# A four-layer attention and convolution kernel on eight cores: wide maxima over 128 rows, filler products, an earlier projection

## The chip, the cores and the metric

One Trainium2 chip, all eight of its cores. Each core runs the same program on one image of a batch of eight and the cores don't talk to each other. The metric is the device time of the slowest core in microseconds (us), median of several runs. Engines are named as in the profile: PE is TensorE's matmul, PEld its weight load, DVE is VectorE, ACT is ScalarE, POOL is GpSimd, SP is SyncE, which here issues DMAs only.

## The reference, cut to what matters

Four layers follow one another on x of 64 channels and 4096 pixels for each image:

```
layer 0: xq = fake_quantise(x); q, k, v = 1x1 convolutions to 32 channels
         z  = softmax(q k^T) v;  out = fake_quantise(xq + 1x1 convolution of fake_quantise(z))
layer 1: similarity = exp(-|q_n - k_m|^2 / (2 sigma^2));  out = x + softmax(similarity) v
layer 2: two 3x3 convolutions with the signs of input and weights, biases and PReLU between
layer 3: f, g (8 channels), h (64);  out = x + 0.5 * h softmax(f g^T)
```

Layers 0 and 3 need the greatest score of each query ahead of its exponentials; layer 1 doesn't.

## The kernel before, in words

Every engine has a program of its own, and semaphores join them. Time is planned in slots: all engines loop over the same slots, and the layout functions at the top (`lay_out_start`, `lay_out_middle` and others) put tasks into them. PE does a task in its slot, ACT and POOL one slot later (`TASKS[slot - 1]`), DVE two slots later (`TASKS[slot - 2]`); within an engine all is in order, so a wait holds up all that is behind it.

Queries are worked in four blocks of 1024. The attention of a block takes 32 slots, one for each chunk of 128 keys: PE makes the scores (`score`, L1055), ACT the exponentials, and some slots later PE weighs the values (`weigh`, L1084 in layer 0, L1108 in layer 3), while DVE, POOL and an accumulating DMA add up denominators. Beside it the maxima of the next block are found: PE makes products (`maximum`, L1197), DVE reduces each (L1266).

Block 0 has no attention beside it, so its maxima stand alone on the path, and for it the kernel has a wide form, `wide_maximum` (L1159 to L1182), 32 times in layer 0 and 32 times in layer 3. A wide maximum covers 128 queries and 1024 keys as two halves of 512, with max(a, b) = a + relu(b - a):

- PE writes the product of the nearer half into the bank `first`, and into the bank `second` the difference of the two products, for which `negated` holds the queries with their sign turned. In layer 0 that is three products of 96 rows (L1177 to L1179: farther, nearer, negated), in layer 3 two of 64 rows (L1173, L1174), as layer 3's tiles hold both halves of keys in one.
- ACT (`find_excess`, L844) takes the relu of `second` into `sim`.
- DVE (`next_maximum`, L1261) adds it to `first` and reduces.

Banks go in rounds of three pairs (`pair_banks`): a pair is free again when ACT has read `second` (`excess_ready`) and DVE has read `first` (`max_taken`); `into` waits for both before the first of the products. One semaphore, `max_ready`, counts the last product; ACT and DVE both wait for it.

```
keys, qc = i // QCHUNKS, i % QCHUNKS
first, second = pair_banks(i)
into(first, second)
...
mm.then_inc(max_ready[L], 1)
reader[first] = (max_taken[L], i + 1)
reader[second] = (excess_ready[L], i + 1)
```

The start: PE makes 12 products of zeros (`warm`, L920), then `project` (L927) makes queries and keys of a 1024-pixel block as ACT's high part (`first_parts`, L765) and DVE's low part (`second_parts`, L1342) need them; `transposed_values` (L956) makes values. The parts of block 0 are placed into `q` and `k` by copies of ACT and DVE, those of blocks 1 to 3 by 12 DMAs each on SP's queue (L583, L586), whose completion `placed` counts. Blocks 0 and 1 are projected in slot 2, block 2 in slot 3, block 3 in slot 4, into the banks SPARE and SUMS in turn; a bank is free when DVE has made the low part. The wide maxima of layer 0 stand in slots 4 to 7, eight to a slot, one block of keys each, and values of blocks 1, 2 and 3 are made at the end of slots 5, 6 and 7. Then DVE reduces the maxima (`own_maxima`, L1380), POOL parts them (L655), PE turns them to rows (`as_rows`, L964), ACT copies the rows, and the attention starts.

The middle (slots counted from m = `MIDDLE_WORK`): mixing (L975), the first convolution (L989) in slots m+3 to m+6, the second in m+8 to m+11, with signs (POOL and DVE, L543) and shifted copies (ACT, L755) between; then `project_tiles` (L938, L944) in m+12 to m+15, whose products in ps_m ACT rounds (L776) and DVE finishes (`finish_tiles`, L1395); then layer 3's values of block 0 and its wide maxima in m+17 to m+20, whose left sides `negated` and `evens` DVE fills (L1398 to L1400) after the first tile.

Of the kernel before, what the change touches and what calls it, by code (L numbers as in the profile page):

```python
# [210 lines left out]
def lay_out_start():  # L211

    for j, (slot, bank, at) in enumerate(((2, SPARE, 3), (2, SUMS, 5), (3, SPARE, 6), (4, SUMS, 7))):
        lay(slot, "qk", 0, j, bank)
        lay(at, "v", 0, j, None, MAX_BANK + j % 2)
    lay_out_wide_maxima(0, (4, 5, 6, 7))
# [67 lines left out]
def lay_out_middle():  # L284
# [8 lines left out]
    for i in range(2):  # L293
        for j in range(BLOCKS):
# [4 lines left out]
            if i == 0:  # L299
                lay(s + 3, "sign", 1, j)  # L300
                lay(s + 4, "below", 1, j)
    for slot, j, bank in ((12, 0, SPARE), (13, 1, SUMS), (14, 2, SPARE), (15, 3, SUMS)):
        lay(m + slot, "tiles", j, bank)
# [32 lines left out]
def program(nc, a_x, a_wall, a_fq, a_conv, a_convn, a_vec, a_cst, out):  # L336
    ctx = ExitStack()
    with ctx:
# [20 lines left out]
        nothing = sb("nothing", [P, HALF], F16)  # L359
# [145 lines left out]
        max_ready = sems("max_ready", (0, 3))  # L505
        max_taken = sems("max_taken", (0, 3))
        negated_ready = sems("negated_ready", (0, 3))
        excess_ready = sems("excess_ready", (0, 3))
# [97 lines left out]
        def _(pool):  # L606


            starts = [(nothing[:, :], 0.0), (ones[:, :], 1.0)]
# [119 lines left out]
            for slot in range(SLOTS):  # L729
                if slot == MIDDLE_WORK + 1:  # L730

                    pool.wait_ge(z_ready[1], BLOCKS)
                    pool.memset(evens[PARTS:P, :], 0.0).then_inc(negated_ready[3], 1)
# [19 lines left out]
        def _(act):  # L753
# [84 lines left out]
            def find_excess(L, i):  # L838

                act.wait_ge(max_ready[L], i + 1)  # L840
# [67 lines left out]
        def _(pe):  # L908
# [7 lines left out]
            def warm(count):  # L916

                into(MAX_BANK + 1)
                for _ in range(count):
                    pe.matmul(landing(MAX_BANK + 1), nothing[:, 0:P], nothing[:, :], start=True, stop=True)  # L920
# [11 lines left out]
            def project_tiles(j, at):  # L932
# [8 lines left out]
                reader[at] = (tile_ready, 2 * j + 1)  # L941
                into(MAX_BANK, MAX_BANK + 1)
# [216 lines left out]
            def wide_maximum(L, i):  # L1159
# [3 lines left out]
                into(first, second)  # L1163
# [5 lines left out]
                if i == 0:  # L1169
                    pe.wait_ge(negated_ready[L], 4 if L == 3 else 1)  # L1170
                queries = slice(qc * P, (qc + 1) * P)
                if L == 3:
                    pe.matmul(landing(first), evens[half(1), queries], tile1[half(1), bank(keys)], start=True, stop=True)  # L1173
                    mm = pe.matmul(landing(second), negated[half(1), queries], tile1[half(1), bank(keys)], start=True, stop=True)  # L1174
                else:
                    own, nearer, farther = q[L][0:PARTS, queries], k[L][0:PARTS, pixels(keys, 0)], k[L][0:PARTS, pixels(keys, 1)]
                    pe.matmul(landing(second), own, farther, start=True, stop=False)  # L1177
                    pe.matmul(landing(first), own, nearer, start=True, stop=True)
# [478 lines left out]
```

## Time and profile before

| | |
|---|---|
| median of 3 runs | 843.7 us (842.66 to 844.66) |
| profiled execution, its own time | 840.8 us |
| span of its slowest core, core 1 (all cores) | 838.2 us (833.8 to 838.2) |
| PE busy, DVE, ACT, POOL | 91%, 60%, 72%, 73% |
| mean granted clock of PE, by core | 0.948 to 0.960 |
| chain that ended last: PE, ACT, issue, DVE, POOL | 65%, 10%, 10%, 8%, 6% |

The granted clock is given as a share of 2.4 GHz: 1.00 is 2.4 GHz and 0.50 is 1.2 GHz; a mean between them mixes the two levels. All times in stretches are of core 1. A row of a timeline has the start, the length, engine, line, operation, the tiles with the rows and columns of the stationary operand (96*128) and of the moving one (96x512), and in brackets the idle time of that engine ahead of it and what ended it. A length includes the way through the array; in a row of equal products their distance from start to start is the time of each.

### The profile page before, as it was taken

The numbers are of one execution on the slowest core, as the hardware profiler recorded it, in microseconds if no ns is written. First come the engines' busy times: TensorE is split into PE (matmuls) and PEld (weight loads), VectorE is DVE, ScalarE is ACT, GpSimd is POOL, SyncE is SP. The second block draws the span as 40 slices with busy tenths as digits, with TensorE's granted clock in tenths as the row PEclk, the third lists the DMA queues.
The fourth block names the chain that finished last, engine by engine and source line by source line (L and its number), as shares of the span: only waits on it lengthen the run. The fifth ranks groups of instructions, "written<-read, shape, count | busy, mean of one in ns | idle before, by whom it ended". The sixth has DMA issues, their size and how long they took to land.

```text
span 838.2 us, 13040 instructions; the slowest of 8 cores (833.8 to 838.2 us)
## 1 busy us (share of the span) xinstructions
PE 765.9 (91%) x4864; PEld 221.0 (26%) x4864; DVE 502.4 (60%) x735; ACT 603.3 (72%) x857; POOL 613.3 (73%) x415
## 2 busy tenths in 40 slices
PE   4789999999999899999999999767989989989997
PEld 1232333333333322222221221331222222222222
DVE  6777878768826664069230120357668888778372
ACT  1565666675687789999999999276646756657683
POOL 8606789779769876699799799460039888789595
PEclk9798999999999999999999999999569999999999
DMA  5102853935820000000000000000006818449142
GB/s 137 37 21 67 161 101 101 179 70 135 166 45 7 14 1 21 1 1 0 1 1 1 1 0 1 1 1 1 0 1 143 159 59 164 92 114 172 45 89 48
DMA packets 17630, 49.44 MB, mean 59 GB/s; under 512 B 3104, under 2 KB 5792, under 8 KB 17568
## 3 DMA queue, kind: packets, MB, share of 16 engines
q0 software_dynamic: 11520, 41.95, 24.3%
q1 hardware_dynamic: 6048, 6.67, 2.9%
q8 instruction: 38, 0.62, 0.3%
q14 instruction: 24, 0.20, 0.1%
HBM read 2.86 MB, written 1.05 MB: 5 GB/s over the span
## 4 chain that ended last, share of the span: by engine, by line
PE 65%; ACT 10%; issue 10%; DVE 8%; POOL 6%; DMA 1%; ACTq 0%; SPq 0%; DVEq 0%; POOLq 0%
PE ps_o L1108 21%; PE ps_s L1055 11%; PE ps_o L1084 8%; PE ps_m L1197 6%; POOL sum_p L694 4%; PE ps_s L1197 4%; ACT probs L868 3%; PE ps_d L1121 3%; ACT sim L888 2%; ACT probs L893 1%; PE ps_s L1173 1%; PE ps_s L1174 1%; DVE sim L1261 1%; PE ps_d L1150 1%; PE ps_d L956 1%
## 5 line engine op out<-in xcount | busy, mean ns | idle before, releaser
L694 POOL TENSOR_TENSOR sum_p<-sum_p,probs 128x1024 f32<-128x1024 f32 x171 | 429.0, 2509 | 36.9 <-ACT probs L893 17.6
L893 ACT ACTIVATE probs<-ps_s 128x512 f32<-128x512 f32 x512 | 277.0, 596 | 136.2 <-PE ps_s L1055 130.1
L1108 PE MATMUL ps_o<-probs,values 128*64 128x512 f32 x1024 | 280.0, 626 | 13.2 <-ACT probs L868 9.0
L1266 DVE TENSOR_REDUCE maxes<-ps_m 128x1 f32<-128x512 f32 x252 | 167.7, 685 | 32.4 <-PE ps_m L1197 28.9
L1055 PE MATMUL ps_s<-q,k 128*128 128x512 f16 x512 | 156.7, 387 | 4.2 <-ACT probs L893 2.9
L888 ACT ACTIVATE sim<-ps_s 128x1024 f32<-128x1024 f32 x128 | 130.2, 1093 | 6.9 <-PE ps_s L1055 6.7
L868 ACT ACTIVATE probs<-sim 128x2048 f32<-128x2048 f32 x64 | 126.9, 1982 | 1.6 <-PE ps_o L1108 1.5
L1266 DVE TENSOR_REDUCE maxes<-ps_s 128x1 f32<-128x512 f32 x132 | 90.7, 687 | 25.3 <-PE ps_s L1197 16.1
L1197 PE MATMUL ps_m<-k,q 96*128 96x512 f16 (+1 forms) x252 | 88.2, 399 | 3.3 <-DVE maxes L1266 2.8
L1084 PE MATMUL ps_o<-probs,values 128*32 128x256 f32 x1024 | 82.0, 392 | 0.3 <-ACT unnorm L755 0.3
L603 DVE COPY unnorm<-ps_o 128x512 f32<-128x512 f32 x4 | 2.8, 692 | 127.5 <-PE ps_d L1121 83.5
L1108 PEld LDWEIGHTS ps_o<-probs,values 128*64 128x64 f32 x1024 | 51.6, 136 | 100.8 <-issue 57.3
L714 POOL DMA_DIRECT2D sum_v<-probs x67 | 65.2, 982 | 17.6 <-ACT probs L893 13.0
L1055 PEld LDWEIGHTS ps_s<-q,k 128*128 128x128 f16 x512 | 37.2, 98 | 120.1 <-issue 44.6
L694 POOL TENSOR_TENSOR sum_p<-probs 128x1024 f32<-128x1024 f32 x12 | 29.3, 2443 | 51.6 <-ACT probs L893 35.6
L1515 DVE TENSOR_TENSOR sum_v<-sum_v,probs 128x1024 f32<-128x1024 f32 x26 | 51.0, 1960 | 24.4 <-ACT probs L893 15.9
L671 POOL TENSOR_SCALAR own<-own 128x8 f32<-128x8 f32 x8 | 3.9, 481 | 82.0 <-DVE own L1380 82.0
L1055 PE MATMUL ps_s<-k,q 32*128 32x512 f16 x256 | 51.9, 395 | 1.2 <-ACT probs L893 1.2
L1197 PE MATMUL ps_s<-k,q 96*128 96x512 f16 (+1 forms) x132 | 52.2, 395 | 0.6 <-DVE maxes L1266 0.4
L1197 PEld LDWEIGHTS ps_m<-k,q 96*128 96x128 f16 (+1 forms) x252 | 21.1, 95 | 75.5 <-DVE maxes L1266 65.2
L1261 DVE CUSTOM_DVE_ANT_0 sim<-ps_s,sim 128x512 f32<-128x512 f32 x44 | 30.1, 691 | 12.8 <-ACT sim L844 10.1
L844 ACT ACTIVATE sim<-ps_s 128x512 f32<-128x512 f32 x44 | 26.2, 597 | 13.8 <-PE ps_s L1179 7.6
(211 smaller groups left out, 735.1 us busy)
## 6 DMA issues: line engine op xcount, KB each, us to landing
sum_v<-probs POOLq DMA_DIRECT2D x80, 512.0 KB, 4.7
xin<-in_x SPq DMA_DIRECT2D x4, 256.0 KB, 7.4
out<-x SPq DMA_DIRECT2D x4, 256.0 KB, 3.5
q<-high SPq DMA_DIRECT2D x28, 32.0 KB, 1.9
k<-high SPq DMA_DIRECT2D x28, 32.0 KB, 1.9
x<-in_convn SPq DMA_DIRECT2D x1, 576.0 KB, 9.6
q<-low SPq DMA_DIRECT2D x14, 32.0 KB, 1.9
k<-low SPq DMA_DIRECT2D x14, 32.0 KB, 1.9
```

Source lines behind the costliest of these rows:

```text
L694: tt(total[:, :], other, probs_of(L, g), ALU.add).then_inc(pool_sum[L], 1)
L714: pool.dma_start(total, probs_of(L, g), accum_op=ALU.add).then_inc(queue_sum[L][chain], 16)
L868: act.activation(probs[:, to:to + 2, :], sim[:, at:at + 2, :], ACT.Exp).then_inc(probs_ready[1], 1)
L888: act.activation(sim[:, g % 4, :], s_tile(g), ACT.Exp).then_inc(sim_ready, 1)
L893: act.activation(probs_of(L, g)[:, bank(t)], landing(score_bank(L, g, t)), ACT.Exp)\
L1055: mm = pe.matmul(ps_s[:, at, :], keys, queries, start=True, stop=True)
L1084: mm = pe.matmul(ps_o[D * a:D * (a + 1), col:col + width], left, right[:, a * width:(a + 1) * width], start=(c == 0 and n == 0), stop=(las ...
L1108: mm = pe.matmul(ps_o[half(t), :], values[L][:, c, :], probs_of(L, g)[:, bank(t)], start=(c == 0), stop=(c == CHUNKS - 1))
L1197: pe.matmul(landing(at), left, right, start=True, stop=True).then_inc(max_ready[L], 1)
L1261: dve.tensor_tensor_reduce(excess(i), landing(pair_banks(i)[0]), excess(i), 1.0, LEAST, ALU.add, ALU.max, maxes[:, at:at + 1]).then_inc(ma ...
L1266: dve.tensor_reduce(maxes[:, at:at + 1], landing(max_bank(L, i)), AX.X, ALU.max).then_inc(max_taken[L], 1)
L1515: tt(total, other, probs_of(L, g), ALU.add).then_inc(vector_sum[L], 1)
```

## The change

- The products of the wide maxima use all 128 rows. For that, rows of the left sides that hold no data are cleared: in layer 0 rows 96 to 127 of block 0 of `q[0]` and of `negated` (two clears on DVE at its very start), in layer 3 rows 0 to 63 of `negated` (a clear on DVE in `finish_tiles`, after the first tile) and of `evens` (a second clear on POOL).
- The products of the difference come first, and a new semaphore, `difference_ready`, counts them for ACT; the product of the nearer half comes last and counts `max_ready` for DVE. `into` waits for `second` ahead of the difference and for `first` ahead of the last product only.
- Filler products (128 rows, 512 columns, of ones in place of zeros) go into free banks: 12 ahead of block 2's projection and 12 after block 3's in slot 3; 8 ahead of the wait for the own maxima of layer 0's block 0; 8 in slot m+7 and 8 in slot m+11 (after the last convolution, ahead of the first tile); 8 in each of the tiles 1 to 3, between their two groups of products.
- Block 3 of layer 0 is projected in slot 3, after block 2, and with it ACT's and DVE's parts of it move one slot forward.

```
--- before.py
+++ after.py
@@ -210,9 +210,12 @@
 
 def lay_out_start():
 
-    for j, (slot, bank, at) in enumerate(((2, SPARE, 3), (2, SUMS, 5), (3, SPARE, 6), (4, SUMS, 7))):
+    for j, (slot, bank, at) in enumerate(((2, SPARE, 3), (2, SUMS, 5), (3, SPARE, 6), (3, SUMS, 7))):
+        if j == 2:
+            lay(slot, "warm", 12, 3)
         lay(slot, "qk", 0, j, bank)
         lay(at, "v", 0, j, None, MAX_BANK + j % 2)
+    lay(3, "warm", 12, 3)
     lay_out_wide_maxima(0, (4, 5, 6, 7))
 
 
@@ -299,6 +302,8 @@
             if i == 0:
                 lay(s + 3, "sign", 1, j)
                 lay(s + 4, "below", 1, j)
+    lay(m + 7, "warm", 8)
+    lay(m + 11, "warm", 8)
     for slot, j, bank in ((12, 0, SPARE), (13, 1, SUMS), (14, 2, SPARE), (15, 3, SUMS)):
         lay(m + slot, "tiles", j, bank)
     lay(m + 16, "v", 3, 0, None, SPARE)
@@ -356,7 +361,7 @@
         ones = sb("ones", [P, P])
         ident = sb("ident", [P, P], F16)
 
-        nothing = sb("nothing", [P, HALF], F16)
+        filler = sb("filler", [P, HALF], F16)
 
         high = sb("high", [P, 2, HALF], F16)
         low = sb("low", [P, 2, HALF], F16)
@@ -503,8 +508,10 @@
         divided = sems("divided")
         z_ready = sems("z_ready", (1, 3))
         max_ready = sems("max_ready", (0, 3))
+        difference_ready = sems("difference_ready", (0, 3))
         max_taken = sems("max_taken", (0, 3))
         negated_ready = sems("negated_ready", (0, 3))
+        rows_cleared = sems("rows_cleared", (0, 3))
         excess_ready = sems("excess_ready", (0, 3))
         own_ready = sems("own_ready")
         rows_ready = sems("rows_ready")
@@ -606,7 +613,7 @@
         def _(pool):
 
 
-            starts = [(nothing[:, :], 0.0), (ones[:, :], 1.0)]
+            starts = [(filler[:, :], 1.0), (ones[:, :], 1.0)]
             starts += [(parts[:, :, :], 0.0) for parts in (own_parts[0], own_parts[1], own_parts[3], key_parts)]
 
             starts += [(own_parts[1][:, :, 2:4], KEY_SCALE), (key_parts[:, :, 0:2], KEY_SCALE)]
@@ -730,7 +737,10 @@
                 if slot == MIDDLE_WORK + 1:
 
                     pool.wait_ge(z_ready[1], BLOCKS)
-                    pool.memset(evens[PARTS:P, :], 0.0).then_inc(negated_ready[3], 1)
+                    pool.memset(evens[PARTS:P, :], 0.0).then_inc(rows_cleared[3], 1)
+                    pool.wait_ge(rows_cleared[3], 1)
+                    pool.memset(evens[0:2 * D, :], 0.0).then_inc(rows_cleared[3], 1)
+                    pool.wait_ge(rows_cleared[3], 2)
                 if slot in OWN:
                     own_maxima(*OWN[slot])
                 for L in LAYERS:
@@ -837,7 +847,7 @@
 
             def find_excess(L, i):
 
-                act.wait_ge(max_ready[L], i + 1)
+                act.wait_ge(difference_ready[L], i + 1)
                 if i >= 8:
 
                     act.wait_ge(max_taken[L], i - 7)
@@ -913,11 +923,11 @@
                 for value in {reader.pop(b) for b in banks if b in reader}:
                     pe.wait_ge(*value)
 
-            def warm(count):
-
-                into(MAX_BANK + 1)
+            def warm(count, at=MAX_BANK + 1):
+
+                into(at)
                 for _ in range(count):
-                    pe.matmul(landing(MAX_BANK + 1), nothing[:, 0:P], nothing[:, :], start=True, stop=True)
+                    pe.matmul(landing(at), filler[:, 0:P], filler[:, :], start=True, stop=True)
 
             def project(L, j, at):
 
@@ -939,6 +949,8 @@
                                    start=True, stop=True)
                 mm.then_inc(proj_ready[3], 1)
                 reader[at] = (tile_ready, 2 * j + 1)
+                if j:
+                    warm(8, j)
                 into(MAX_BANK, MAX_BANK + 1)
                 for t in range(2):
                     mm = pe.matmul(ps_m[:, t, :], wall[half(t), WTILE:WTILE + P], x2[half(t), bank(j)], start=True, stop=True)
@@ -1160,24 +1172,26 @@
 
                 keys, qc = i // QCHUNKS, i % QCHUNKS
                 first, second = pair_banks(i)
-                into(first, second)
+                into(second)
                 if qc == 0:
                     if L == 3:
                         pe.wait_ge(tile_ready, 2 * keys + 2)
                     else:
                         pe.wait_ge(placed[L][keys], PLACED)
                 if i == 0:
-                    pe.wait_ge(negated_ready[L], 4 if L == 3 else 1)
+                    pe.wait_ge(negated_ready[L], {0: 1, 3: 4}[L])
+                    pe.wait_ge(rows_cleared[L], 2)
                 queries = slice(qc * P, (qc + 1) * P)
                 if L == 3:
-                    pe.matmul(landing(first), evens[half(1), queries], tile1[half(1), bank(keys)], start=True, stop=True)
-                    mm = pe.matmul(landing(second), negated[half(1), queries], tile1[half(1), bank(keys)], start=True, stop=True)
+                    mm = pe.matmul(landing(second), negated[:, queries], tile1[:, bank(keys)], start=True, stop=True)
+                    own, nearer = evens[:, queries], tile1[:, bank(keys)]
                 else:
-                    own, nearer, farther = q[L][0:PARTS, queries], k[L][0:PARTS, pixels(keys, 0)], k[L][0:PARTS, pixels(keys, 1)]
+                    own, nearer, farther = q[L][:, queries], k[L][:, pixels(keys, 0)], k[L][:, pixels(keys, 1)]
                     pe.matmul(landing(second), own, farther, start=True, stop=False)
-                    pe.matmul(landing(first), own, nearer, start=True, stop=True)
-                    mm = pe.matmul(landing(second), negated[0:PARTS, queries], nearer, start=False, stop=True)
-                mm.then_inc(max_ready[L], 1)
+                    mm = pe.matmul(landing(second), negated[:, queries], nearer, start=False, stop=True)
+                mm.then_inc(difference_ready[L], 1)
+                into(first)
+                pe.matmul(landing(first), own, nearer, start=True, stop=True).then_inc(max_ready[L], 1)
                 reader[first] = (max_taken[L], i + 1)
                 reader[second] = (excess_ready[L], i + 1)
 
@@ -1218,6 +1232,8 @@
                 if slot in ROWS_OF_MAXIMA:
                     L, j = ROWS_OF_MAXIMA[slot]
                     into(*(SPARE,) if L == 0 else (MAX_BANK, MAX_BANK + 1))
+                    if L == 0 and j == 0:
+                        warm(8, SUMS)
                     pe.wait_ge(own_ready[L], j + 1)
                     for h in range(2):
 
@@ -1280,6 +1296,8 @@
                 return tt(dst, src, u2, ALU.add)
 
             def prepare():
+                dve.memset(q[0][PARTS:P, 0:BLOCK], 0.0).then_inc(rows_cleared[0], 1)
+                dve.memset(negated[PARTS:P, :], 0.0).then_inc(rows_cleared[0], 1)
                 dve.wait_ge(vec_loaded, 16)
                 dve.reciprocal(v(V_RSIN), v(V_SIN))
                 dve.reciprocal(v(V_RSOUT), v(V_SOUT)).then_inc(sizes_ready, 1)
@@ -1395,6 +1413,7 @@
                 stt(to, to, v(V_MASK2), ps_m[:, :, :].rearrange("p a b -> p (a b)"), ALU.mult, ALU.add).then_inc(tile_ready, 1)
                 if j == 0:
                     dve.wait_ge(tile_ready, 2)
+                    dve.memset(negated[0:2 * D, :], 0.0).then_inc(negated_ready[3], 1)
                     ts(negated[2 * D:PARTS, :], tile2[2 * D:PARTS, 0:BLOCK], -1.0, None, ALU.mult).then_inc(negated_ready[3], 1)
                     dve.tensor_copy(negated[PARTS:P, :], tile2[PARTS:P, 0:BLOCK]).then_inc(negated_ready[3], 1)
                     dve.tensor_copy(evens[2 * D:PARTS, :], tile2[2 * D:PARTS, 0:BLOCK]).then_inc(negated_ready[3], 1)
```

## Rows read from the trace of the kernel before

**Rows 1.** Page of the slowest core: granted clock by slice; one costly group
```profile
PEclk9798999999999999999999999999569999999999
...
L844 ACT ACTIVATE sim<-ps_s 128x512 f32<-128x512 f32 x44 | 26.2, 597 | 13.8 <-PE ps_s L1179 7.6
```

**Rows 2.** Windows of 5 us: busy (x) of PE, PEld, DVE, ACT, POOL; clock; DMA
```profile
65.00:70.00 5.00, 4.50 (x12) 1.53 (x12) 3.73 (x7) 2.81 (x6) 0.34 (x1) 0.50 0.00 0
```

**Rows 3.** The same view in layer 3's wide maxima
```profile
595.00:600.00 5.00, 5.00 (x13) 1.07 (x12) 3.76 (x11) 3.13 (x6) 0.00 (x0) 0.50 0.00 0
```

**Rows 4.** PE's order of time, start: fillers, first maxima, a late projection
```profile
9.77 4.52 PE L920 MATMUL ps_m<-nothing 128*128 128x512 f16 x12
...
28.06 0.59 PE L1177 MATMUL ps_s<-k,q 96*128 96x512 f16 x1 [4.16 <-DVE zt L1350]
...
29.29 0.63 PE L1177 MATMUL ps_s<-k,q 96*128 96x512 f16 x1
...
36.58 1.08 PE L927 MATMUL ps_o<-xq,wall 64*64 64x512 f32 x4
```

**Rows 5.** PE's order of time, wide maxima at full clock, rows, first slots
```profile
40.03 0.38 PE L1177 MATMUL ps_m<-k,q 96*128 96x512 f16 x1 [0.33 <-DVE maxes L1261]
40.25 0.38 PE L1178 MATMUL ps_m<-k,q 96*128 96x512 f16 x1
...
42.46 0.38 PE L1177 MATMUL ps_m<-k,q 96*128 96x512 f16 x1 [0.33 <-DVE maxes L1261]
...
52.75 1.10 PE L956 MATMUL ps_m<-wall,xq 128*128 128x64 f32 x8 [1.53 <-DVE maxes L1261]
...
64.02 0.41 PE L964 MATMUL ps_d<-ident,own_parts 128*32 128x128 f16 x8 [1.97 <-POOL own_parts L655]
...
65.72 1.03 PE L1055 MATMUL ps_s<-q,k 128*128 128x512 f16 x2 [0.50 <-ACT q L755]
...
71.94 0.60 PE L1055 MATMUL ps_s<-q,k 128*128 128x512 f16 x2
...
73.48 0.60 PE L1055 MATMUL ps_s<-q,k 128*128 128x512 f16 x2
```

**Rows 6.** VectorE's order of time, start
```profile
27.83 0.74 DVE L1342 SCALAR_TENSOR_TENSOR low<-ps_o,vec,high 128x512 f16<-128x512 f32 x1
...
39.84 0.69 DVE L1261 CUSTOM_DVE_ANT_0 sim<-ps_s,sim 128x512 f32<-128x512 f32 x1
...
40.48 0.69 DVE L1261 CUSTOM_DVE_ANT_0 sim<-ps_s,sim 128x512 f32<-128x512 f32 x1
...
62.72 0.19 DVE L1380 TENSOR_REDUCE own<-maxes 128x8 f32<-128x32 f32 x1
```

**Rows 7.** SP's queue, start: last low-part transfer of block 1
```profile
30.38 0.57 SPq L586 DMA_DIRECT2D k<-low  x1
```

**Rows 8.** PE's order of time, middle: second convolution and tiles
```profile
558.99 4.48 PE L989 MATMUL ps_s<-padded,conv_w 128*64 128x512 bf16 x24 [4.24 <-ACT padded L755]
...
566.86 1.06 PE L938 MATMUL ps_d<-x,wall 64*32 64x512 f32 x8
...
572.57 1.55 PE L944 MATMUL ps_m<-x,wall 64*128 64x512 f32 x4 [2.60 <-DVE q L1395]
...
576.64 1.13 PE L944 MATMUL ps_m<-x,wall 64*128 64x512 f32 x4 [0.66 <-DVE q L1395]
...
580.30 1.13 PE L944 MATMUL ps_m<-x,wall 64*128 64x512 f32 x4 [1.54 <-DVE q L1395]
```

**Rows 9.** VectorE by form over the whole run: its one kind of clear
```profile
L1424 DVE MEMSET conv_w<- 128x192 uint32 x2 | 0.4, 218 | 0.2
```

**Rows 10.** POOL's order of time, middle
```profile
542.04 8.26 POOL L543 TENSOR_SCALAR padded<-x,vec 64x512 bf16<-64x512 f32 x4 [1.91 <-DVE x L1460]
```

**Rows 11.** PE's order of time, layer 3: first wide maximum, and rows
```profile
582.45 0.39 PE L1173 MATMUL ps_s<-k,unnorm 64*128 64x512 f16 x1
...
614.83 0.62 PE L964 MATMUL ps_m<-ident,own_parts 128*32 128x128 f16 x8 [2.72 <-POOL own_parts L655]
```

More of the change, by code:

```diff
@@ L211, in lay_out_start @@
 def lay_out_start():
-    for j, (slot, bank, at) in enumerate(((2, SPARE, 3), (2, SUMS, 5), (3, SPARE, 6), (4, SUMS, 7))):
+    for j, (slot, bank, at) in enumerate(((2, SPARE, 3), (2, SUMS, 5), (3, SPARE, 6), (3, SUMS, 7))):
+        if j == 2:
+            lay(slot, "warm", 12, 3)
         lay(slot, "qk", 0, j, bank)
         lay(at, "v", 0, j, None, MAX_BANK + j % 2)
+    lay(3, "warm", 12, 3)
     lay_out_wide_maxima(0, (4, 5, 6, 7))
@@ L357, in program @@
         ident = sb("ident", [P, P], F16)
-        nothing = sb("nothing", [P, HALF], F16)
+        filler = sb("filler", [P, HALF], F16)
         high = sb("high", [P, 2, HALF], F16)
@@ L606, in _ @@
         def _(pool):
-            starts = [(nothing[:, :], 0.0), (ones[:, :], 1.0)]
+            starts = [(filler[:, :], 1.0), (ones[:, :], 1.0)]
             starts += [(parts[:, :, :], 0.0) for parts in (own_parts[0], own_parts[1], own_parts[3], key_parts)]
@@ L914, in into, with warm @@
                     pe.wait_ge(*value)
-            def warm(count):
-                into(MAX_BANK + 1)
+            def warm(count, at=MAX_BANK + 1):
+                into(at)
                 for _ in range(count):
-                    pe.matmul(landing(MAX_BANK + 1), nothing[:, 0:P], nothing[:, :], start=True, stop=True)
+                    pe.matmul(landing(at), filler[:, 0:P], filler[:, :], start=True, stop=True)
             def project(L, j, at):
@@ L941, in project_tiles @@
                 reader[at] = (tile_ready, 2 * j + 1)
+                if j:
+                    warm(8, j)
                 into(MAX_BANK, MAX_BANK + 1)
@@ L1162, in wide_maximum @@
                 first, second = pair_banks(i)
-                into(first, second)
+                into(second)
                 if qc == 0:
@@ L1169, in wide_maximum @@
                 if i == 0:
[L1170 removed]
+                    pe.wait_ge(negated_ready[L], {0: 1, 3: 4}[L])
+                    pe.wait_ge(rows_cleared[L], 2)
                 queries = slice(qc * P, (qc + 1) * P)
                 if L == 3:
[L1173 to L1174 removed]
+                    mm = pe.matmul(landing(second), negated[:, queries], tile1[:, bank(keys)], start=True, stop=True)
+                    own, nearer = evens[:, queries], tile1[:, bank(keys)]
                 else:
[L1176 removed]
+                    own, nearer, farther = q[L][:, queries], k[L][:, pixels(keys, 0)], k[L][:, pixels(keys, 1)]
                     pe.matmul(landing(second), own, farther, start=True, stop=False)
[L1178 to L1180 removed]
+                    mm = pe.matmul(landing(second), negated[:, queries], nearer, start=False, stop=True)
+                mm.then_inc(difference_ready[L], 1)
+                into(first)
+                pe.matmul(landing(first), own, nearer, start=True, stop=True).then_inc(max_ready[L], 1)
                 reader[first] = (max_taken[L], i + 1)
@@ L1220, in _ @@
                     into(*(SPARE,) if L == 0 else (MAX_BANK, MAX_BANK + 1))
+                    if L == 0 and j == 0:
+                        warm(8, SUMS)
                     pe.wait_ge(own_ready[L], j + 1)
```

16 lines of the change are left out of this document (12 added, 4 removed).

## The prediction

> **What bounds the kernel now.** I read the page first, then the clock in windows, then each engine's order of time in the stretches that the diff touches. The page's clock row shows PE granted nearly the full 2.4 GHz but for two places, the start and slices 25 to 29 (524 to 629 us) [rows 1]. The windows say what the clock does there: in the first slots of layer 0's attention PE is busy 4.50 of 5 us at 0.50 [rows 2], and among layer 3's wide maxima it is busy 5.00 of 5.00 us, still at 0.50 [rows 3]. So being busy was not enough there; those products use 64 rows of the array. The 12 zero products at the start use 128 rows: at the half-clock distance of 0.41 us (three products from 28.06 to 29.29) twelve would take 5.1 us, and they took 4.52, so the clock rose within them, zeros or not; products of 96 rows start at half clock at 28.06 and stand 0.22 us apart at 40.03 [rows 4, 5]. I read from this that the rows used count, not the data.
>
> Both wide-maxima stretches, and the tiles ahead of the second, lie on the path alone, since no attention runs beside them; what is gained there reaches the end, as layers 0, 1 and 3 follow with PE nearly always busy.
>
> The profiled execution took 840.8 us (838.2 of span, 2.6 around it); the median shown is 2.9 above it. I sum against 840.8 and add 2.9.
>
> **Start, up to the rows of layer 0.** Now the first wide maximum starts at 28.06 [rows 4]. Block 3's projection moves ahead of it. Its bank SUMS is freed by DVE's low part of block 1, at 27.83 + 0.74 = 28.6 [rows 6], so PE waits there with everything behind it. Then follow the projection, 1.08 at full clock [rows 4], twice that at half, and 12 fillers, 12 x 0.22 = 2.6 at full, 12 x 0.41 = 4.9 at half. The first maximum so starts between 32.3 and 35.7. The wait until 28.6 is long enough that the clock likely falls, as it had after the 4.16 us ahead of 28.06, and rises again within the fillers; I take the middle, 34.0, 6 us later than now. The 12 fillers ahead of block 2's projection are covered by that same wait. ACT's high part of block 3 now stands ahead of all its relus and waits for block 1's transfers; SP issues the last at 30.38 [rows 7], so it would have to land over 3 us later to matter. SP's twelve DMAs of block 3 stay behind block 2's, whose low parts wait for DVE's eighth maximum as now; needed some 17 us after that, I cost them at nothing, or up to 0.5 us if they are late.
>
> Against this the pace rises. Three maxima now take 42.46 - 40.03 = 2.43, 0.81 each; the bracket shows PE waiting for DVE's read [rows 5]. With the difference first, ACT starts one product sooner, and PE needs DVE's bank only for its last product. What is left are engine limits: PE 3 x 0.22 = 0.65, DVE 40.48 - 39.84 = 0.64 [rows 6], ACT 0.60 [rows 1]. I take 0.65; 0.81 is the other end. DVE's first maximum starts 34.0 + two products and their tail 0.6 + ACT 0.7 = 35.3. Thirty-two take 20.8, to 56.1. DVE's two low parts, now together in one slot, add 1.5. The values of block 2 still wait for DVE's 24th maximum (the 1.53 before 52.75 [rows 5]): from there 1.1 of products, 0.5 of difference, 0.7 of ACT leave DVE idle 2.3. So DVE ends at 59.9. From `own_maxima` to the rows is 64.02 - 62.72 = 1.3 [rows 5, 6], to 61.2. The 8 fillers there follow PE's last product (58.7) and block 3's values (1.0): 1.75 more, to 61.5, just past the wait meant to hide them. Rows at 61.5 for 64.02: **-2.5** (-4.2 for a start at 32.3, -0.8 for 35.7). DVE's two clears at its program's start lie ahead of its first wait for data; PE needs them 28 us on: nothing.
>
> **First slots.** From 65.72 to 71.94 three slots take 6.2 at half clock [rows 2, 5]; a slot at full clock takes 73.48 - 71.94 = 1.54, three 4.6. PE arrives from fillers without the 1.97 idle. **-1.5** (0 if the clock falls again, -2.2 if the rows speed up too).
>
> **Middle.** The 8 fillers of slot m+7 fall into 4.24 idle before 558.99 [rows 8]: nothing. Those of m+11 stand straight ahead of the first tile at 566.86, where PE has no idle: 1.75 late. ACT and DVE were still at the last convolution then, so I let 0.7 of it through. DVE's new clear in the first tile's chain: 512 words for 192 in the only such row, 0.218 x 512/192 = 0.58 [rows 9]. The fillers in tile 1 fit its 2.60 idle and keep the clock: 1.55 becomes 1.13, -0.4. In tiles 2 and 3 a round is 580.30 - 576.64 = 3.66, of which PE's own 1.13 leaves 2.5; 1.06 + 1.75 of work go in: 0.25 late at most, with slack in one of the two. Sum **+0.8** (-1.0 if the fillers keep the second convolution's clock up, +2.5 if they run at half). POOL's second clear is as long as the first and fits the 1.91 idle before 542.04 [rows 10].
>
> **Layer 3's wide maxima.** From the first product to the rows now: 614.83 - 582.45 = 32.4 [rows 11]. After: 1.3 until DVE's first, 32 x 0.64 = 20.5 with DVE as the limit (PE needs 2 x 0.22), 0.5 for block 1's values in their midst, 1.3 to the rows: 23.6. **-8.7.** If PE stayed at half clock, 32 x 0.85 + 3.3 = 30.5, -1.9; a clock that comes and goes gives -4 to -6. Behind them no filler covers the 2.72 idle, so the first slots likely stay slow: **-0.5** (0 to -2, by layer 0's).
>
> **Sum:** -2.5 - 1.5 + 0.8 - 8.7 - 0.5 = -12.4; 828.4 for this execution, **831** for the median.
>
> The Trainium skill has a rule that speaks against this: TensorE: Matmul & The Clock Gate, section Why this matters for your kernels, advises keeping TensorE busy continuously to have the full clock. By that rule the row at 595 us should show 1.00; it shows 0.50 [rows 3], and the trace disagrees.
>
> **Rivals.**
> - *Busyness alone, or something other than rows, sets the clock* (the rule just named), so that 128 rows change nothing in layer 3: its term shrinks to -1.9 and the half microsecond behind it goes. 843.7 - 2.5 - 1.5 + 0.8 - 1.9 = 838.6. For it: 64 rows is only one way in which those products differ. Against it: the 12 zero products [rows 4].
> - *The early projection gives its gain back*: fillers and projection run at half clock behind the wait for DVE's low part, the first maximum starts at 35.7 or later and some maxima at half clock follow. The start's term is 0: 833.8. For it: the clock has just stood idle there.
> - *The split signal brings nothing*, as DVE needs both banks anyway and the pace stays at 0.81 in both layers: the start becomes +2.6, layer 3's term -8.7 + 32 x 0.17 = -3.3: 841.8. Against it: PE, DVE and ACT each have 0.16 to spare.
> - *Slower*: constant operands and zero rows don't hold the clock, and every filler runs at 0.41 ahead of real work. Place: the start (+3.7), the first tile and the tile rounds (each round then 1.9 + 3.3 for the 2.5 that is free, +10), while layer 3 gives only -1.9: about +12, 856. It decides once the fillers' excess is over the 12.7 which the other terms give. Against it: the same zero products [rows 4].
>
> That the change doesn't do what it says I rule out from the diff: rows, order and signals are all in it.
>
> **How the numbers follow.** Forecast 66%, its own range 826.5 to 835; early projection 17% (833.8); busyness 7% (838.6); signal 5% (841.8); slower 3% (856); 2% for better than the sum, where the rows of layer 3 keep the clock through. The range 826.5 to 837.5 takes the first two and the unknown starts, clears and idle clocks; it leaves out the rest, about 17%. 0.2% (1.7 us) is about what a measurement of this kernel tells from no change: faster 0.94, same 0.03 (from signal), slower 0.03.
>
> **What would show it.** Clock at or near 1.00 through layer 3's wide maxima, at 0.64 to 0.66 from one to the next in both layers, some 23 to 24 us from first product to rows. First wide maximum of layer 0 at 33 to 35, later than now, rows at 60 to 62. Clock at 1.00 in layer 0's first slots. Tile rounds of 3.7 to 3.9. Wrong I am if layer 3's maxima still stand 0.85 apart, if their clock reads 0.50, or if rows of layer 0 come after 64.

## The result and the profile after

The changed kernel takes 830.7 us (median of 829.88, 830.48, 830.88 and 831.47) where the kernel before takes 843.25 beside it: ratio 0.9849, 95% interval 0.9831 to 0.9866. Run once more for the experiments it gave 830.1 (829.68 to 830.46), ratio 0.9834 [0.9813, 0.9855]. Some executions were disturbed, with one die at a lower clock throughout; all medians and ratios here are of the others. So the time fell where the forecast put it. The profiled execution, on which the sum was made, did not: it took 829.88, 10.9 less than the 840.8 of before, and the sum had said 12.4. The medians agree because this execution stood 0.8 under its median and the one of before 2.9 (by the median of the runs shown first).

The page's head and its clock row (slices of 20.7 us) show the change at a glance:

```profile
span 827.7 us, 13135 instructions; the slowest of 8 cores (822.2 to 827.7 us)
PEclk9899999999999999999999999999979999999999
```

The two slices at 0.5 and 0.6 [rows 1] (the 29th and the 30th, 587 to 629 us, where layer 3's wide maxima and first slots ran; the prediction read 524 to 629) have become one at 0.7, and it lies behind layer 3's rows. The slowest core is now core 3; all rows of after are of it unless another core is named.

PE's order of time, start, up to the first wide maxima:

```profile
20.94 2.75 PE L930 MATMUL ps_s<-filler 128*128 128x512 f16 x12
23.62 1.08 PE L937 MATMUL ps_d<-xq,wall 64*64 64x512 f32 x4
28.46 1.97 PE L937 MATMUL ps_o<-xq,wall 64*64 64x512 f32 x4 [3.76 <-DVE low L1360]
30.36 4.44 PE L930 MATMUL ps_s<-filler 128*128 128x512 f16 x12
34.64 0.38 PE L1190 MATMUL ps_s<-k,q 128*128 128x512 f16 x1
...
35.29 0.38 PE L1190 MATMUL ps_s<-k,q 128*128 128x512 f16 x1
```

Block 3's projection stands 3.76 us idle for DVE's low part, as forecast, then runs at half clock (1.97, against 1.08 in [rows 4]), as do most of the fillers. The first maximum starts at 34.64, and then 0.65 lies between one maximum and the next (34.64 to 35.29), where it was 0.81 [rows 5]. The same engine, rows and first slots of layer 0:

```profile
60.59 1.89 PE L930 MATMUL ps_o<-filler 128*128 128x512 f16 x8
62.42 0.41 PE L976 MATMUL ps_d<-ident,own_parts 128*32 128x128 f16 x8
...
64.14 0.61 PE L1067 MATMUL ps_s<-q,k 128*128 128x512 f16 x2 [0.77 <-ACT q L765]
...
68.11 0.60 PE L1067 MATMUL ps_s<-q,k 128*128 128x512 f16 x2
```

Rows at 62.42 for 64.02, and three slots in 3.97 us (64.14 to 68.11) for 6.2 [rows 5]: the clock is full there. The middle:

```profile
550.78 1.90 PE L930 MATMUL ps_m<-filler 128*128 128x512 f16 x8
555.09 4.54 PE L1001 MATMUL ps_s<-padded,conv_w 128*64 128x512 bf16 x24 [2.42 <-ACT padded L765]
559.79 2.83 PE L1001 MATMUL ps_s<-padded,conv_w 128*64 128x512 bf16 x24 [0.16 <-ACT padded L765]
562.56 1.90 PE L930 MATMUL ps_m<-filler 128*128 128x512 f16 x8
564.39 1.06 PE L948 MATMUL ps_d<-x,wall 64*32 64x512 f32 x8
...
573.15 1.13 PE L956 MATMUL ps_m<-x,wall 64*128 64x512 f32 x4
...
577.04 1.13 PE L956 MATMUL ps_m<-x,wall 64*128 64x512 f32 x4
...
579.09 0.38 PE L1186 MATMUL ps_s<-k,zt 128*128 128x512 f16 x1
```

The fillers of slot m+7 didn't keep the clock for the convolution behind them (4.54, as the 4.48 of [rows 8]); those in the tiles did: every second group takes 1.13, and a round is 3.89 (573.15 to 577.04). Layer 3's wide maxima on DVE, and then windows of 5 us as in [rows 2, 3]:

```profile
587.36 0.69 DVE L1277 CUSTOM_DVE_ANT_0 sim<-ps_s,sim 128x512 f32<-128x512 f32 x1
...
587.97 0.69 DVE L1277 CUSTOM_DVE_ANT_0 sim<-ps_s,sim 128x512 f32<-128x512 f32 x1
```

```profile
585.00:590.00 5.00, 4.17 (x18) 1.06 (x15) 3.88 (x15) 4.37 (x9) 0.00 (x0) 1.00 0.01 2
...
595.00:600.00 5.00, 4.95 (x17) 0.89 (x15) 5.00 (x17) 4.89 (x9) 0.00 (x0) 1.00 0.00 0
...
605.00:610.00 5.00, 4.66 (x14) 0.80 (x12) 3.93 (x7) 3.07 (x6) 2.80 (x2) 0.50 0.00 0
```

The clock reads 1.00 where it read 0.50, 0.61 from one maximum to the next, with DVE busy without a gap in the second window; in the first it waits 1.12 us behind the values of block 1. Behind the rows it falls all the same (605 to 610 us). Between the two slowest cores, each stage by the first row of the next (the last one by the span):

| us, core 1 before, core 3 after | before | after | difference | forecast |
|---|---|---|---|---|
| start to the rows of layer 0 | 64.02 | 62.42 | -1.6 | -2.5 |
| to the fourth score | 7.92 | 5.69 | -2.2 | -1.5 |
| to layer 3's first wide maximum | 510.51 | 510.98 | +0.5 | +0.8 |
| to the rows of layer 3 | 32.38 | 23.66 | -8.7 | -8.7 |
| to the end of the span | 223.37 | 224.95 | +1.6 | -0.5 |

The means of all eight cores are near this: -1.6, -1.9, -0.7, -8.5, +1.6.

### The profile page after: what moved, and what is told of

It reads as the page before. It is cut to its first block, busy times and chain, and to the rows that moved or that the text cites. A ratio compares the mean times of both kernels' runs of the same rounds, so it can differ in the third digit from the quotient of the medians.

```text
span 827.7 us, 13135 instructions; the slowest of 8 cores (822.2 to 827.7 us)
## 1 busy us (share of the span) xinstructions
PE 765.6 (92%) x4936; PEld 224.9 (27%) x4936; DVE 499.6 (60%) x738; ACT 602.8 (73%) x857; POOL 614.0 (74%) x416
## 4 chain that ended last, share of the span: by engine, by line
PE 62%; issue 11%; ACT 9%; DVE 9%; POOL 7%; DMA 2%; ACTq 0%; SPq 0%; POOLq 0%; DVEq 0%
PE ps_o L1120 20%; PE ps_s L1067 11%; PE ps_o L1096 8%; PE ps_m L1211 6%; POOL sum_p L701 5%; ACT probs L878 4%; PE ps_s L1211 3%; PE ps_d L1133 3%; ACT sim L898 2%; DVE sim L1277 2%; DMA sum_v<-probs 1%; ACT probs L903 1%; PE ps_s L930 1%; DVE maxes L1282 1%; PE ps_d L1162 1%
## 5 line engine op out<-in xcount | busy, mean ns | idle before, releaser
L1277 DVE CUSTOM_DVE_ANT_0 sim<-ps_s,sim 128x512 f32<-128x512 f32 x44 | 29.0, 688 | 10.9 <-ACT sim L854 10.9
L1096 PEld LDWEIGHTS ps_o<-probs,values 128*32 128x32 f32 x1024 | 20.3, 108 | 51.9 <-issue 38.1
```

The lines of the kernel that those rows point to most:

```text
L1096: mm = pe.matmul(ps_o[D * a:D * (a + 1), col:col + width], left, right[:, a * width:(a + 1) * width], start=(c == 0 and n == 0), stop=(las ...
L1277: dve.tensor_tensor_reduce(excess(i), landing(pair_banks(i)[0]), excess(i), 1.0, LEAST, ALU.add, ALU.max, maxes[:, at:at + 1]).then_inc(ma ...
```

## The experiments

Two questions were put: what holds the clock, and what each part is worth. "Stage" times are read from PE's order of time on each of the eight cores, as in the table.

**1. Rows in layer 3 alone**, on the kernel before (both clears and full operands; nothing else):

```
-  pe.matmul(landing(first), evens[half(1), queries], tile1[half(1), bank(keys)], ...)
-  mm = pe.matmul(landing(second), negated[half(1), queries], tile1[half(1), bank(keys)], ...)
+  pe.matmul(landing(first), evens[:, queries], tile1[:, bank(keys)], ...)
+  mm = pe.matmul(landing(second), negated[:, queries], tile1[:, bank(keys)], ...)
```

> The kernel before, with one part of the change: layer 3's wide maxima over all 128 rows (and the clears for that), order and signal as before, no fillers, no moved projection. My theory (rows set the clock): PE's clock is at or near 1.00 through layer 3's wide maxima, one signal keeps the pace at about 0.74 us (three in 2.2 us on the core that kept the clock longest before), so first product to rows takes 27 us instead of 32.4 and the time is about 838. Rival (busyness or something else than rows sets the clock): the clock stays at 0.50, 32 us, time 843 to 844.

834.9 us (834.03 to 835.72), ratio 0.9902 [0.9881, 0.9922], 3 us better than expected. A window of core 4:

```profile
595.00:600.00 5.00, 4.04 (x15) 0.87 (x14) 4.13 (x15) 4.05 (x8) 0.00 (x0) 1.00 0.00 0
```

PE is busy for less of the time than before (4.04 against 5.00 [rows 3]) and has twice the clock. From the first maximum to the rows it takes 26.4 us on every core (32.1 on the mean before): 5.7 of the 6.3 us by which the mean span of the cores fell (836.4 to 830.1) are in this stage. The medians differ by 8.6, as the profiled executions stand at different distances from theirs. The rows added, zeros on the left side and data on the right, alone brought the full clock; busyness does not.

**2. The same from the other side**: the change with layer 3's products back at 64 rows, with all signals, fillers and clears.

```
-  mm = pe.matmul(landing(second), negated[:, queries], tile1[:, bank(keys)], ...)
-  own, nearer = evens[:, queries], tile1[:, bank(keys)]
+  mm = pe.matmul(landing(second), negated[half(1), queries], tile1[half(1), bank(keys)], ...)
+  own, nearer = evens[half(1), queries], tile1[half(1), bank(keys)]
```

> The changed kernel with layer 3's wide maxima back at 64 rows; clears, signals and fillers stay. Theory (the rows that the products use set the clock): 0.50 in those maxima, 27.6 to 30.6 us from the first product to the rows where the change has 23.7, so 4 to 7 us over the change: 835 to 838. Rival (signal and fillers alone keep the clock): 1.00, 23.7 us, no difference from the change, 831.

836.0 us (835.71 to 839.29), 0.9915 [0.9892, 0.9937], and 26.9 to 30.4 us in that stage. Core 4:

```profile
585.00:590.00 5.00, 4.22 (x21) 1.86 (x20) 3.69 (x13) 3.68 (x8) 0.00 (x0) 0.99 0.02 5
590.00:595.00 5.00, 5.00 (x13) 1.63 (x12) 4.38 (x15) 3.39 (x7) 0.00 (x0) 0.50 0.00 0
595.00:600.00 5.00, 5.00 (x13) 1.69 (x12) 4.08 (x12) 3.58 (x6) 0.00 (x0) 0.50 0.00 0
```

It comes in at full clock, from the tiles' fillers, and loses it at 589.9 among its 64-row products, 0.8 us behind an idle of 0.76; then it stays at 0.50 with PE busy without a gap up to 600 us. The change, with 128 rows, is as idle at this place (4.17 of 5 us busy for 4.22, with one wait of 0.81) and keeps 1.00.

**3. The split signal alone**, on the kernel before (96 and 64 rows, no fillers, start as before):

```
-  act.wait_ge(max_ready[L], i + 1)
+  act.wait_ge(difference_ready[L], i + 1)
-  into(first, second)
+  into(second)
-  pe.matmul(landing(first), own, nearer, ...)
...
+  mm.then_inc(difference_ready[L], 1)
+  into(first)
+  pe.matmul(landing(first), own, nearer, ...).then_inc(max_ready[L], 1)
```

> The kernel before, with one part of the change: difference first and its own signal, in both layers; rows 96 and 64 as before, no fillers, no moved projection. My theory (the pace at full clock is set by the one signal): layer 0's maxima stand 0.65 apart instead of 0.81 once the clock is up, rows of layer 0 come 4 to 5 us sooner (58 instead of 62 to 64), layer 3's stay at half clock and at 0.85 with PE as the limit; time about 838 to 839. Rival (the split signal brings nothing, as DVE needs both banks): pace 0.81, time 843.

837.1 us (836.11 to 839.90), 0.9933 [0.9911, 0.9955]. Layer 0 takes 30.1 to 34.0 us from the first maximum to the rows, in the kernel before 35.7 to 37.0; layer 3 takes 27.5 to 30.6, before 29.8 to 32.6. So the signal has a gain of its own, at a clock that still falls to 0.50 in layer 3.

**4. One signal in the changed kernel**: 128 rows and fillers stay, order and waits are the old ones (the edit of experiment 3 undone, of which two lines are shown):

```
-  act.wait_ge(difference_ready[L], i + 1)
+  act.wait_ge(max_ready[L], i + 1)
-  into(second)
+  into(first, second)
```

> The changed kernel with the old order of products and one signal for ACT and DVE; 128 rows and fillers stay. Theory (the split signal gives the pace of 0.61 to 0.65 us): 0.74 to 0.81 from one maximum to the next at clock 1.00, in layer 0 some 4 to 5 us more from the first maximum to the rows than the change's 27.8, in layer 3 26.4 for 23.7; 6 to 8 us over the change: 837 to 839. Rival (at full clock the order doesn't matter): within 1 us of the change, 830 to 832.

840.5 us (839.16 to 841.70), 0.9957 [0.9939, 0.9974], 10 us over the change and 1.5 more than expected. From one row to the next three maxima pass (core 7; clock 1.00 in both stretches):

```profile
39.82 0.38 PE L1189 MATMUL ps_s<-k,q 128*128 128x512 f16 x1 [0.33 <-DVE maxes L1275]
...
42.25 0.38 PE L1189 MATMUL ps_s<-k,q 128*128 128x512 f16 x1 [0.33 <-DVE maxes L1275]
...
593.24 0.38 PE L1185 MATMUL ps_m<-k,unnorm 128*128 128x512 f16 x1 [1.06 <-DVE maxes L1275]
...
595.45 0.38 PE L1185 MATMUL ps_m<-k,unnorm 128*128 128x512 f16 x1 [0.47 <-DVE maxes L1275]
```

0.81 in layer 0 and 0.74 in layer 3, with PE waiting for DVE. The stages grow by 4.8 (27.8 to 32.6, on seven cores) and 3.1 (23.65 to 26.75); 2.3 more, on the mean of the cores, are in the last layer's attention. At full clock it is the order of the products together with their two signals that sets the pace; the two were not taken apart.

**5. The start as before**: the change without the early projection and without the 24 fillers of slot 3.

```
-  ... (3, SPARE, 6), (3, SUMS, 7)
-  lay(slot, "warm", 12, 3)
-  lay(3, "warm", 12, 3)
+  ... (3, SPARE, 6), (4, SUMS, 7)
```

> The changed kernel with its start undone: block 3 of layer 0 projected in slot 4 again, none of the 24 fillers in slot 3; all else as changed. My theory (the early projection and its fillers put the first maximum 7 us later and give back most of what the pace gains): first maximum at 26 to 28, some at half clock, rows of layer 0 at 57 to 60 instead of 61 to 62.4, time 827 to 829. Rival (fillers and early projection pay): rows at 62 or later, time 832 to 834.

824.8 us (823.42 to 825.62), 0.9778 [0.9759, 0.9797]: 5 to 6 us **under** the change (830.7, and 830.1 in experiment 8), and 2 under what was expected. Core 1, first maximum and the one where the clock comes back:

```profile
28.14 0.59 PE L1187 MATMUL ps_s<-k,q 128*128 128x512 f16 x1 [3.99 <-DVE k L1363]
...
33.05 0.38 PE L1187 MATMUL ps_s<-k,q 128*128 128x512 f16 x1
```

It begins at half clock (0.43 from product to product) and still is far ahead: rows at 56.7 to 58.8 on the eight cores, where the change has 59.0 to 62.4. On the mean that is 3.5 us; another 2.4 lie in the last layer's attention (221.7 for 224.1 from layer 3's rows to the end), which no edit here touched.

**6. Which half of the start it is**: all 24 fillers kept, block 3 projected in slot 4 again.

```
-  ... (3, SPARE, 6), (3, SUMS, 7)
+  ... (3, SPARE, 6), (4, SUMS, 7)
```

> The changed kernel with block 3 projected in slot 4 as before, but all 24 fillers of slot 3 kept. Theory (what cost time at the start is the wait of the early projection for DVE's low part, while fillers in an idle stretch only keep the clock): first maximum at 26.3 to 28, at full clock at once, rows of layer 0 at 55 to 57.5, 0 to 2 us under the version without fillers and projection (824.8): 822 to 825. Rival (the fillers themselves delay the first maximum, as they run at half clock behind an idle): first maximum at 30 or later, rows at 58 or later, 825.5 to 829.

825.8 us (825.41 to 826.18), 0.9782 [0.9758, 0.9806]. Core 1:

```profile
25.42 2.76 PE L930 MATMUL ps_s<-filler 128*128 128x512 f16 x12
28.62 0.38 PE L1190 MATMUL ps_s<-k,q 128*128 128x512 f16 x1 [0.43 <-issue]
```

The fillers lie in the idle stretch and delay the first maximum by half a microsecond on this core (28.62 for 28.14), 0.3 on the mean; it now starts at full clock, and the rows come at 54.4 to 58.2, 1.2 us ahead of experiment 5 on the mean. That part went about as the theory had it. The time did not: the last layer's attention, not touched here, took 1.8 us more on the mean of the cores than in experiment 5. So the early projection is what costs, 5.5 us of the first maximum (33.4 against 27.9, means), and from there to the rows it saves 0.9 (27.8 against 28.7).

**7. No fillers in the middle**: those of m+7, m+11 and the tiles taken out of the change.

```
-  lay(m + 7, "warm", 8)
-  lay(m + 11, "warm", 8)
-  if j:
-      warm(8, j)
```

> The changed kernel without the fillers of the middle: none in slots m+7 and m+11 and none in tiles 1 to 3; all else as changed. My theory (the 8 fillers ahead of the first tile cost 1.8 us on the path and the others give the clock back for about as much): the tiles' clock falls to 0.50 on most cores, the last convolution to the first wide maximum takes 18.4 to 21 us instead of 19.3, time 830 to 832, not told from the changed kernel. Rival (the fillers pay by keeping the clock): 833 or more.

827.9 us (826.53 to 829.41), 0.9817 [0.9794, 0.9840]: 2 to 3 us under the change, with intervals that overlap, though the middle is no faster. From the first convolution's first product to the first wide maximum it takes 36.4 on the mean, 35.4 with the fillers: the first tile comes 1.3 sooner and the tiles take 17.0 for 14.7. On core 5 the clock is gone at the second tile:

```profile
560.22 1.13 PE L952 MATMUL ps_m<-x,wall 64*128 64x512 f32 x4
...
564.94 2.08 PE L952 MATMUL ps_m<-x,wall 64*128 64x512 f32 x4 [2.60 <-DVE q L1409]
```

What is gained again lies in the last layer's attention (behind its third weighing 210.0 for 212.3), which no edit here touched.

**8. The change again**, unaltered, beside experiments 2, 4 and 6 on one chip.

> The changed kernel itself, unaltered, beside the other three on one chip. If the 2 to 3 us by which its last layer's attention was longer in its first profile belong to the kernel, it gives 831 again (829.5 to 832) and 224 us from layer 3's rows to the end; if they belong to the chip of that run, it gives 828 and 222.

830.1 us; from layer 3's rows to the end 222.1 to 225.1, mean 223.9. So the longer last layer came again. It is not shown to belong to the kernel alone: experiments 5 and 7, which have the short one, ran together with 1 and 3 on one chip, for which no run of the change is on record. Two things make the stretch longer, waits and the clock. On core 1 of the change's first profile the clock is at 1.00 from 614 us to the end of the attention, and still it takes 210.2 us behind the third weighing, where the three such cores of the kernel before take 208.8 to 209.1. The difference comes at the turn to the last block of queries, where PE waits for POOL's parts of the maxima; POOL in turn had waited for an accumulating transfer 14 us earlier:

```profile
762.93 0.41 PE L976 MATMUL ps_m<-ident,own_parts 128*32 128x128 f16 x8 [1.49 <-POOL own_parts L662]
```

```profile
749.11 0.86 POOL L721 DMA_DIRECT2D sum_v<-probs  x1 [1.37 <-DMA sum_v<-probs]
```

Six of the eight cores have such a wait of 1.36 to 1.73 us at one of the turns between blocks, seven in the repeat; the kernel before and experiments 5 and 7 have it on no core. Why the transfer comes late is open.

The other thing is the clock. Within the attention of the second block of queries, some 78 us behind the rows, PE once waits for DVE's maxima. Core 1, that wait and the window behind it:

```profile
680.37 0.38 PE L1211 MATMUL ps_m<-k,q 32*128 32x512 f16 x1 [1.39 <-DVE maxes L1282]
```

```profile
680.00:685.00 5.00, 4.42 (x20) 0.90 (x20) 4.00 (x7) 2.17 (x4) 3.77 (x3) 0.71 0.91 200
```

The same on core 2 of the same execution, its window about as far behind the wait:

```profile
678.02 0.39 PE L1211 MATMUL ps_m<-k,q 32*128 32x512 f16 x1 [1.40 <-DVE maxes L1282]
```

```profile
678.00:683.00 5.00, 4.77 (x30) 1.14 (x30) 4.93 (x8) 3.26 (x6) 4.07 (x3) 1.00 1.01 219
```

Equal waits, 1.39 and 1.40; behind them 0.71 of the clock on one core and 1.00 on the other.

**9. Zeros in the fillers** in place of ones:

```
-  starts = [(filler[:, :], 1.0), (ones[:, :], 1.0)]
+  starts = [(filler[:, :], 0.0), (ones[:, :], 1.0)]
```

> The changed kernel with zeros in the fillers in place of ones. Theory (the rows used set the clock, not the data): the same clock in every stretch, 14.7 us from the first tile to layer 3's first maximum, first slots of layer 0 at 1.00, 829.5 to 831. Rival (zeros don't hold the clock): 0.50 in the tiles and in layer 0's first slots, 2 to 4 us more: 832 to 834.

831.1 us (829.07 to 832.30), 0.9836 [0.9811, 0.9860]; no difference from the change (0.9834 in experiment 8). Stages: 27.8 in layer 0 on every core, 14.7 from the first tile to the first wide maximum, 23.65 in layer 3. A window of its core 0 in the tiles:

```profile
572.00:577.00 5.00, 5.00 (x26) 1.65 (x25) 3.15 (x4) 2.15 (x4) 0.00 (x0) 1.00 0.00 0
```

**10. Fillers ahead of layer 3's rows too**, added to the change:

```
-  if L == 0 and j == 0:
+  if j == 0:
       warm(8, SUMS)
```

> The changed kernel with 8 fillers ahead of the wait for layer 3's first own maxima too, as layer 0 has them. Theory (the clock falls behind layer 3's rows because of the 2.6 us idle ahead of them, so the half microsecond forecast there could not come): 1.00 through layer 3's first slots, the third weighing some 9 us after the rows where the change has 11.2 to 12.6, 2 to 4 us under the change: 826 to 828. Rival (the 32-row scores and maxima behind the rows lose the clock by themselves, fillers or not): 0.50 there again within 5 us, 829 to 831.

828.9 us (827.91 to 832.73), 0.9827 [0.9800, 0.9853]: not to be told from the change. Core 7:

```profile
599.65 1.89 PE L930 MATMUL ps_o<-filler 128*128 128x512 f16 x8 [0.27 <-ACT sim L854]
601.93 0.41 PE L976 MATMUL ps_m<-ident,own_parts 128*32 128x128 f16 x8 [0.39 <-POOL own_parts L662]
...
603.41 0.39 PE L1067 MATMUL ps_s<-k,q 32*128 32x512 f16 x2
...
605.60 0.60 PE L1067 MATMUL ps_s<-k,q 32*128 32x512 f16 x2
```

The idle is filled (0.39 left of 2.63) and the clock falls nonetheless, among scores of 32 rows: 2.7 to 4.6 us behind the rows on the eight cores, where in the change it falls between 0.9 us ahead of them and 1.6 behind. So it falls later, but the third weighing comes no sooner (11.8 us behind the rows on the mean, 11.9 in the change). My theory, that the idle alone takes it, fell; the rival held. Layer 0 keeps its clock at the same place with scores of 128 rows.

**11. The terms put together**: block 3 in slot 4 with all 24 fillers, no fillers in m+7 and m+11, fillers in the tiles and ahead of layer 3's rows (edits of 6 and 10, and of 7 the first two lines):

```
-  ... (3, SPARE, 6), (3, SUMS, 7)
+  ... (3, SPARE, 6), (4, SUMS, 7)
-  lay(m + 7, "warm", 8)
-  lay(m + 11, "warm", 8)
-  if L == 0 and j == 0:
+  if j == 0:
       warm(8, SUMS)
```

> Block 3 projected in slot 4 again with the 24 fillers kept, no fillers in slots m+7 and m+11, those of the tiles kept, and 8 fillers ahead of layer 3's rows. If the terms add: 825.5 for the start, 1.4 less for the fillers straight ahead of the first tile, 2 to 4 less behind layer 3's rows: 820 to 823. If the clock falls in the tiles without the fillers of the convolution (rival), the tiles take 16 to 18 us and not 14.7, and it is 822 to 826.

823.0 us (821.74 to 824.72), **0.9743 [0.9722, 0.9764]**: the best, some 8 us under the change. That is the upper end of what was expected if the terms add. The tiles take 15.7, between the change's 14.7 and the rival's, but not by the clock, which reads 1.00 all through them; core 0 shows what holds them up:

```profile
564.10 1.13 PE L954 MATMUL ps_m<-x,wall 64*128 64x512 f32 x4 [0.77 <-DVE q L1411]
```

The first tile comes 1.2 us sooner on the mean than in the change, DVE is still at the convolution's last outputs, and PE waits for it in the second tile. From the first convolution to the first wide maximum 35.2 are left of the change's 35.4.

**12. Fillers among layer 3's first scores**, added to 11, as a test of what 10 left:

```
+  for slot in (-1, 0, 1):
+      lay(START[L] + slot, "warm", 4, SUMS)
```

> The combined kernel (823.0) with 4 more fillers in each of the three slots ahead of layer 3's first weighing, where only 32-row products run. Theory (those 32-row products lose the clock behind layer 3's rows): 1.00 there for most cores, the third weighing 8.5 to 10 us after the rows where the combined kernel has 11.3 to 12.2, 820 to 822. Rival (something else lets it fall there, or the fillers hold up scores that the path needs): 11 us or more, 823 or more.

823.9 us (823.00 to 824.50), 0.9766 [0.9739, 0.9794]. Core 7, the second group of fillers and the scores behind it, and a window of the same place:

```profile
600.82 1.04 PE L930 MATMUL ps_o<-filler 128*128 128x512 f16 x4
601.79 0.39 PE L1067 MATMUL ps_s<-k,q 32*128 32x512 f16 x2
```

```profile
599.00:604.00 5.00, 4.65 (x27) 1.47 (x29) 4.36 (x8) 2.17 (x4) 0.48 (x1) 1.00 0.00 0
```

The clock stays at 1.00 and the third weighing comes 10.1 us after the rows on every core, for 11.9 on the mean in 11 (forecast: 8.5 to 10). So fillers among the 32-row products hold the clock, much as the theory had it. Whether the few rows take it or the short idle moments among those products (0.55, 0.37 and 0.21 us on core 7 in 11) is not separated, as the fillers change both. And the time is no better: behind that weighing the attention takes 212.9 on the mean for 210.7. On six of the eight cores the clock falls later in that attention, on four of them already at the turn to the second block of queries, where no core lost it in 11. At that turn every core also waits for POOL's parts, 1.4 to 1.7 us, where PE waits 0.8 in 11; so the gain is spent.

## Why the prediction was right, and where it was not

**What sets the clock** (the reading of [rows 2 to 5]) held from both sides: 64 rows to 128 brought layer 3 from 0.50 to 1.00 (experiment 1), 128 to 64 took it back (2), zeros serve as well as ones in the fillers (9). The rule that spoke against it is in the Trainium skill, TensorE: Matmul & The Clock Gate, section Why this matters for your kernels: keep TensorE busy continuously. The traces disagree here: 64-row products read 5.00 of 5 us busy at 0.50 in experiment 2, and the change reads 4.17 of 5 at 1.00.

**Layer 3's wide maxima**, -8.7 forecast and measured. That it fits to the tenth is luck: the pace was 0.61 for 0.64, a microsecond over 32 maxima, and the wait for block 1's values, 1.12 for 0.5, and the way to the first maximum took most of that back. Both causes were needed: without the rows 4.5 us are lost of it (experiment 2, 28.2 on the mean for 23.65), without the signal 3.1 (4).

**The split signal** was put at 0.65 in layer 0 and 0.64 in layer 3; 0.65 and 0.61 came. The rival in which it brings nothing is out by experiments 3 and 4: with one signal, 0.4% is left of the change's 1.7%.

**The start**, -2.5, gave -1.6: the first maximum at 34.64 for 34.0, the rest of the way 27.8 for 27.5; the rows, at 62.42, came 0.4 behind the 60 to 62 I had named. Most of the miss is the size of that one guess between 32.3 and 35.7. The rival of the early projection was put as a condition on the start (35.7 or later) that did not come true, but its core did: the projection puts the first maximum 5.5 us later and brings back 0.9 (6). I had the cost in the sum and never asked what it bought.

**First slots**, -1.5, gave -2.2, since rows and first scores both ran at full clock: the upper bound I had named (-1.9 on the mean of the cores).

**The middle**, +0.8, gave +0.5 together with all that lies between; the second convolution kept its half clock, as taken. Inside it two terms missed and cancel: on the mean the first tile comes 1.3 later behind the first convolution (20.7 for 19.4 before) and the tiles take 1.5 less (14.7 for 16.2). By itself the change's middle is a microsecond better than without its fillers (7).

**Behind layer 3's rows** the step failed: -0.5 was forecast, +1.6 came. It blamed the 2.72 idle ahead of the rows; filling it brought nothing (10), and what held the clock there was fillers among the 32-row products (12). And it let the last layer's attention pass as unchanged. Behind the third weighing that took 1.5 us more on the mean than before (212.3 for 210.8). Part of this is PE's waits for POOL's parts at the turns (8); part is the clock, which reads 0.50 there for 5.1 us on the mean of the cores, before for 4.0 (both up to 8 us ahead of the end). Why the clock falls on one core and not on another after the same wait (8), and whether the kernel or the chip makes the 2 us between runs that are the same there (5 against 6, 7 against 8), stays open. No run was made to take these waits away.

So that the forecast of 831 was met within half a microsecond is luck in part, as two errors cancel: the sum was 1.5 too hopeful, and the distance of the profiled execution from its median, taken over from before, was 2.1 too large.

## What to carry to other kernels

Where PE reads full busyness at half clock, look at how many rows its products use before looking for idle time: rows of zeros may be worth as much as a reordering (alone they brought 8.6 us here, the split signal alone 6.4; experiments 1 and 3). A few 128-row fillers among narrow products can hold the clock too, but here they saved no time (12). Cost a moved step by what it waits for in its new place *and* by what its old place had cost; here the second was under a microsecond and the prediction never asked. And read a gain through to the end of the program: an eighth of what was won here (1.6 of 12.5 us on the slowest cores) was given back where nothing had been edited.

## What was not expected of the hardware

Zeros and ones in the fillers gave the same clock in every stage. Behind layer 3's rows, among products of 32 rows, the clock fell to 0.50 within 5 us of 128-row fillers (10), and it read 0.50 with PE busy 4.66 of 5 us on 32-row products and a weighing (the window from 605 us in the change); with four fillers to a slot among them it stayed at 1.00. And equal waits of 1.4 us were followed by 1.00 on one core and 0.71 on another of the same execution, so part of this kernel's time was decided by no edit here.
